# Sixteen coefficients per edge and their rounding remainder computed by GpSimd in place of VectorE

### What is the reference?

```python
bx = linear_basis(edge_attr[:, 0], 4)      # [E, 4]
by = linear_basis(edge_attr[:, 1], 4)      # [E, 4]
t = (bx[:, :, None] * by[:, None, :]).reshape(-1, 16)
for k in range(16):
    msg = msg + t[:, k, None] * (x_j @ w_flat[k])
out = jax.ops.segment_sum(msg, row, num_segments=12500)
```

### Which lines change?

The product and the remainder become GpSimd instructions. The product of turn t+1 stands behind GpSimd's loads of slot 2 of turn t, the remainder behind those of slot 3. `prepare` keeps the one-hot `oh8` on VectorE, with a semaphore of its own, `places_made`. The first block of GpSimd's loads is taken out of its loop. In the path for far edges one wait in layer 1 is split.

```diff
+            def coefficients(turn, t):
+
+                of_turn = slice(t * TURN, (t + 1) * TURN)
+                if not (isinstance(turn, int) and turn == 0):
+                    pool.wait_ge(t_rest, turn)
+                if not (isinstance(turn, int) and turn < 2):
+                    pool.wait_ge(t_ready, turn * SLOTS - (SLOTS - 2))
+                pool.sem_inc(coefs_settled, 1)
+                nc.gpsimd.tensor_tensor(coef0[:, :, :].rearrange("p t (u v) -> p t u v", v=NB),
+                                        hats[:, 0, of_turn, :].unsqueeze(3).to_broadcast([P, TURN, NB, NB]),
+                                        hats[:, 1, of_turn, :].unsqueeze(2).to_broadcast([P, TURN, NB, NB]), ALU.mult).then_inc(coef_made, 1)
+
+            def rest_of_t(turn, third):
+
+                pool.wait_ge(t_first, turn + 1)
+                pool.sem_inc(coefs_settled, 1)
+                nc.gpsimd.tensor_tensor(t_parts[:, third, 1, :, :], coef0[:, :, :], t_parts[:, third, 0, :, :],
+                                        ALU.subtract).then_inc(t_rest, 1)
+
             def load_turns(b):
...
+                    if s == 2:
+                        if t == BT - 1:
+                            pool.wait_ge(hats_ready, b + 2)
+                        coefficients(b * BT + (t + 1), (t + 1) % BT)
+                    if s == 3:
+                        rest_of_t(b * BT + (t + 1), THIRD[(t + 1) % BT])
+
+            pool.wait_ge(hats_ready, 1)
+            coefficients(0, 0)
+            rest_of_t(0, 0)
+            load_turns(0)
+            with pool.Fori(0, LAST) as k:
+                load_turns(k + 1)
...
                 if b is not None:
                     act.wait_ge(coef_made, b * BT + BT)
+                    act.wait_ge(places_made, b * BT + BT)
...
             def widen_near(b, sl):
-                act.wait_ge(coef_made, b * BT + (t + 1))
+                act.wait_ge(places_made, b * BT + (t + 1))
...
             def prepare(t, third):
                 turn = slice(t * TURN, (t + 1) * TURN)
-                nc.vector.tensor_tensor(coef0[:, :, :].rearrange("p t (u v) -> p t u v", v=NB),
-                                        hats[:, 0, turn, :].unsqueeze(3).to_broadcast([P, TURN, NB, NB]),
-                                        hats[:, 1, turn, :].unsqueeze(2).to_broadcast([P, TURN, NB, NB]), ALU.mult)
                 nc.vector.tensor_tensor(oh8[:, third, :, :], near16[:, turn].unsqueeze(2).to_broadcast([P, TURN, LO]),
-                                        iota_lo[:, :].unsqueeze(1).to_broadcast([P, TURN, LO]), ALU.is_equal).then_inc(coef_made, 1)
-
-            def rest_of_t(turn, third):
-
-                dve.wait_ge(t_first, turn + 1)
-                nc.vector.tensor_tensor(t_parts[:, third, 1, :, :], coef0[:, :, :], t_parts[:, third, 0, :, :],
-                                        ALU.subtract).then_inc(t_rest, 1)
+                                        iota_lo[:, :].unsqueeze(1).to_broadcast([P, TURN, LO]), ALU.is_equal).then_inc(places_made, 1)
...
             def between_layers():
                 dve.wait_ge(acc_done, 1)
+                dve.wait_ge(t_rest, NBLOCKS * BT + 1)
```

More of the change, by code:

```diff
@@ L293, in build @@
         keys_made, dst_made, order_ready, order_stored = sem("keys_made"), sem("dst_made"), sem("order_ready"), sem("order_stored")
+        places_made, coefs_settled = sem("places_made"), sem("coefs_settled")
         sort_step, block_step, chain_step = sem("sort_step"), sem("block_step"), sem("chain_step")
@@ L567, in load_turns @@
                                             p_rows[ds(node, LO), :].rearrange("n (k c) -> (n k) c", c=PARTS * F)).then_inc(h_here[s], 16)
-            with pool.Fori(0, NBLOCKS) as b:
-                load_turns(b)
+                    if s == 2:
[10 more added lines that the diff above has]
+                load_turns(k + 1)
             pool.wait_ge(h_stored, 16)
@@ L1109, in edge_block @@
                         prepare((t + 1) % BT, THIRD[(t + 1) % BT])
-                    if s == 3:
-                        rest_of_t(b * BT + (t + 1), THIRD[(t + 1) % BT])
                     if s == 1 and t > 0:
@@ L1146, in _ @@
             prepare(0, 0)
-            rest_of_t(0, 0)
             edge_block(0)
@@ L1426, in _ @@
                         dve.wait_ge(rows_here, b * (16 * BT) + (16 * t + 16))
-                        for k in range(4):
+                        for k in range(3):
                             dve.wait_ge(attrs_here[k], b * (16 * BT) + (16 * t + 16))
-                        dve.sem_inc(left_made, 4)
+                        dve.sem_inc(left_made, 3)
                         dve.sem_inc(matched, 2)
+                        dve.wait_ge(attrs_here[3], b * (16 * BT) + (16 * t + 16))
+                        dve.sem_inc(left_made, 1)
                         with dve.Fori(0, TURN) as j:
```

### Where does the old version spend its time?

One profiled execution on the slowest core, in us unless ns is written; L12 is line 12 of the kernel. 1 busy time (PEld: TensorE's weight loads), 2 busy tenths in 40 slices (PEclk: granted clock), 3 DMA queues, 4 the chain that ended last, 5 costly groups with the idle time before them and its releaser, 6 DMA issues.

```text
span 6252.6 us, 172677 instructions
## 1 busy us (share of the span) xinstructions
PE 5258.8 (84%) x48276; PEld 4169.5 (67%) x48276; DVE 5154.6 (82%) x14310; ACT 2098.5 (34%) x3908; POOL 3341.7 (53%) x4417
## 2 busy tenths in 40 slices
PE   4687888788878887888787899898998998999997
PEld 3465666566656665666565777777777777777776
DVE  6798999899989998999997777777777777777775
ACT  4566666666666666666651000000000000000000
POOL 1333333333333333333323777777777777777775
PEclk8798999999989998999998888898898888988987
DMA  3322222222222222222211222212122222122221
GB/s 110 53 45 49 47 47 45 49 47 46 46 49 46 46 46 48 46 46 46 47 29 23 27 27 27 27 25 29 25 27 28 27 27 27 25 29 25 27 28 20
DMA packets 880499, 239.74 MB, mean 38 GB/s; under 512 B 769371, under 2 KB 856034, under 8 KB 879362
## 3 DMA queue, kind: packets, MB, share of 16 engines
q0 software_dynamic: 142800, 131.36, 12.9%
q1 hardware_dynamic: 736562, 94.65, 9.7%
HBM read 208.64 MB, written 16.95 MB: 36 GB/s over the span
## 4 chain that ended last, share of the span: by engine, by line
PE 42%; DVE 26%; issue 16%; POOL 7%; ACT 4%; DVEq 2%; SPq 1%; DMA 1%; ACTq 0%; POOLq 0%
PE acc L1652 15%; PE acc L1534 10%; DVE space L1048 8%; POOL late L581 7%; PE acc L1666 6%; DVE space L1040 4%; PE ps_o L1673 3%; PE ps_s L1684 3%; DVE space L1020 3%; DVE g L1289 2%; PE ps_s L1491 2%; DVE g L1026 1%; ACT g L655 1%; DVE late L1066 1%; PE ps_s L1520 1%
## 5 line engine op out<-in xcount | busy, mean ns | idle before, releaser
L581 POOL DMA_INDIRECT late<-h_rows,ids x2250 | 2150.7, 956 | 830.1 <-issue 655.7
L1534 PE MATMUL acc<-space 125*128 125x391 f16 (+46 forms) x15350 | 2066.9, 280 | 251.6 <-DVE space L1048 247.2
L1652 PE MATMUL acc<-w_bd,g 128*128 128x256 f16 x11375 | 1594.3, 308 | 187.1 <-DVE late L1306 80.3
L1534 PEld LDWEIGHTS acc<-space 125*128 125x128 f16 x15350 | 1229.5, 99 | 697.7 <-DVE space L1048 324.1
L566 POOL DMA_DIRECT2D late<-p_rows x1250 | 735.6, 588 | 1684.4 <-issue 1322.1
L1652 PEld LDWEIGHTS acc<-w_bd,g 128*128 128x128 f16 x11375 | 1249.0, 112 | 469.5 <-issue 129.6
L675 ACT CAST space<-ps_s 128x512 f16<-128x512 f32 x1875 | 954.6, 515 | 963.4 <-PE ps_s L1491 882.9
L1048 DVE TENSOR_SCALAR space<-iota_hi,late 125x772 f16<-125x772 f16 (+59 forms) x3200 | 992.5, 381 | 8.5 <-PE acc L1534 7.3
L1491 PE MATMUL ps_s<-g,space 128*128 128x128 f16 x6250 | 703.0, 231 | 242.6 <-DVE g L1026 161.2
L1289 DVE TENSOR_SCALAR g<-late,p_hi 128x384 f16<-128x384 f16 (+1 forms) x3250 | 899.5, 351 | 0.0
L1666 PE MATMUL acc<-late 128*119 128x17 f32 x6250 | 724.2, 259 | 116.9 <-DMA late<-h_rows,ids 113.8
(11 more groups left out here) (153 smaller groups left out, 3611.6 us busy)
## 6 DMA issues: line engine op xcount, KB each, us to landing
space<-order_rows POOLq DMA_DIRECT2D x625, 160.0 KB, 3.4
late<-h_rows,ids POOLq DMA_INDIRECT x2250
late<-p_rows SPq DMA_DIRECT2D x1875, 8.0 KB, 1.9
late<-src_rows SPq DMA_DIRECT2D x125, 224.0 KB
late<-p_rows POOLq DMA_DIRECT2D x1250, 8.0 KB, 2.1
late<-in_edge_attr SPq DMA_DIRECT2D x375, 48.0 KB
p_rows<-g SPq DMA_DIRECT2D x26, 512.0 KB, 2.6
late<-in_edge_attr SPq DMA_DIRECT2D x125, 56.0 KB
```

Of the source, the lines that this page charges most:

```text
L581: nc.gpsimd.indirect_dma_start(out=feats[:, j, 0:F], out_offset=None, in_=h_rows, in_offset=bass.IndirectOffsetOnAxis(ap=ids[:, t, j:j + 1 ...
L1534: last = nc.tensor.matmul(acc[:, bank, at:at + n], lhs[0:BTILES, g % KRING, q, r - KSTART[g], :], oh_hi[0:BTILES, r % OH_RING, off:off + n ...
L1652: last = nc.tensor.matmul(ps_f[m % 2][:, j * PARTS * P:(j + 1) * PARTS * P], ohT[:, c, at:at + P], h_tab[:, c, :, :, :].rearrange("p l q f ...
```

### How long did it take before?

| | |
|---|---|
| median of three runs | 6251.99 us (6249.98 to 6252.18) |
| profiled execution, time | 6254.28 us |
| profiled execution, span | 6252.6 us |
| TensorE busy | 5258.8 us (84%) |
| VectorE busy | 5154.6 us (82%) |
| ScalarE busy | 2098.5 us (34%) |
| GpSimd busy | 3341.7 us (53%) |

### What was predicted before the run?

Layer 0 was taken as bound by VectorE. Per turn a 2.0 us stall against 1.14 us saved loses 0.85 x 125 = 106 us; 15 us at block beginnings are added: 6370 us, range 6220 to 6470.

### Did it help?

New time over old: 1.0606, so slower.

The changed kernel takes 6629.17 us (6624.56 to 6637.98, four runs) against 6250.98 us: a ratio of 1.0606, interval 1.0593 to 1.062, or 378 us lost. The profiled execution has a span of 6629.0 us.

A forecast was written before the change was run, and what follows sets the result against it.

The forecast's parts named there:

- The main cause: Layer 0, slot 4's order load: GpSimd's remainder waits for ScalarE's cast before it, losing the four-slot lead once per turn.
- VectorE's stall: Before slot 4's comparison in each turn: VectorE waits 2.0 us for the order load, against 1.14 us saved.
- the beginnings of the blocks: Where a block begins, GpSimd fetches tile bases before the first order load, with the lead gone: 15 us added.
- GpSimd's time from the end of the cast to the issue of the load: Slot 3: cast ends at 2005.38, remainder assumed 1.2 us on GpSimd, slot 4's order load issued near 2006.9.
- The end of the cast: Slot 3 in one turn's trace: VectorE's products end at 2004.20, ScalarE's cast at 2005.38.
- The next comparison: Slot 4's comparison, in one turn's trace: starts at 2008.89, or 2008.32 without the remainder; load lands near 2010.3.
- the 142 us saved: Product and remainder leave VectorE: 1.14 us in each of 125 turns, 142 us if nothing takes their place.
- The strongest case that it named against itself: Remainder no slower on GpSimd, load late by a microsecond, partly absorbed by VectorE's waits: 6200 us; chance of faster 0.17.
- The coefficients made in slot 2: Made on GpSimd in slot 2, needed in slot 3: early, as GpSimd gets there sooner than VectorE did.
- The moved wait of the path for far edges: In the path for far edges, which isn't taken: the moved wait costs nothing.

### Why was the prediction right in its cause and wrong in its size?

**The main cause was foreseen, and the runs show it.** The prediction said that GpSimd, which issues each slot's order load four slots ahead, loses that lead once per turn, because the remainder stands in its program before the load of slot 4 and waits for ScalarE's cast in slot 3. Measured: slot 4's load was issued 18.3 us before its comparison in the old kernel and 3.5 us before it in the changed one (medians of 125 turns), and VectorE idles 445.4 us before the comparisons that need such loads (10.1 us before the change), the load's 3.4 us unchanged. With the remainder moved behind the loads of slot 4 and nothing else, the kernel took 6308.56 us: 321 of the 378 us were back. With the old kernel and only the wait added, it took 6460.34 us, 208 us more than before.

**The size was the step that failed.** The prediction put VectorE's stall at 2.0 us per turn, and 15 us more for the beginnings of the blocks. Before slot 4's comparison the stall is 384.5 / 125 = 3.08 us per turn, 135 us more in all. The terms:

- GpSimd's time from the end of the cast to the issue of the load, put at 1.5 us (1.2 for the remainder, an assumption, and 0.3 not accounted for). Its mean is 2.25 us over the turns between 1000 and 1800 us, because the remainder takes 2.0 us in the changed kernel; at 0.75 us x 125 this is 94 us. The operation is not that slow in itself: with the product left on VectorE the same remainder took 1.18 us, and 1.06 us behind the loads of slot 4.
- The end of the cast, read from one turn as 1.18 us after slot 3's spreading. In the changed kernel the mean is 1.63 us, 0.45 us x 125 = 56 us more. The product's move does this: the mean is 1.63 us too with the product alone on GpSimd, and 1.24 us in the old kernel.
- The next comparison was placed well, 4.12 us after the end of slot 3's spreading against 4.15 us measured, but by luck. The turn that was read was one of the longest (4.78 us between the starts of slot 3's and slot 4's spreading, where 32 turns of the old trace have a mean of 4.41), and in the changed kernel the longer fp16 operations made up for it. The load then lands about 1.63 + 2.25 + 3.4 = 7.3 us after slot 3's spreading, 3.1 us after slot 4's, and 3.1 us is the mean gap in the trace.
- The blocks' beginnings, put at 15 us. The first comparisons of the blocks idle 43.5 us. 20.2 us of these the profile puts down to issue and not to the load, and their cause is open.

**A term was missing: what GpSimd's operations do to VectorE's.** The prediction counted the 142 us saved in full. VectorE's work did fall by 143.0 us, but its busy time rose by 24.2 us, so 167 us came back in its other operations, 120 us of them in three groups of fp16 operations: the spreading, the comparisons and the one-hot rows. The rest is spread thin, and not all of it need be GpSimd's doing: the old kernel with only the wait added has 15.7 us more busy time of VectorE, with none of these groups over 1 us longer. With the product alone on GpSimd the exchange is plain: 71.4 us taken off, 70.1 us added to the comparisons and one-hot rows, 6257.84 us against 6252. With the remainder alone on GpSimd, behind the loads of slot 4, it is 71.6 us taken off and 82.4 us added to the one-hot rows, 6255.78 us against 6252.5. With both operations on GpSimd and the remainder behind the loads of slot 4 the change still gains nothing: 6308.56 us.

**The sum, with what the runs measured:** 445 - 10 us of waiting before the comparison, less 143 us of work moved, plus 167 us in its other operations, is 459 us. The measured loss is 378. Some 80 us are given back by waits of VectorE that became shorter or vanished: before the scatter's products and the spreading they fell from 246 to 197 us, 18 us before its remainder are gone, and the two longest waits of layer 1 fell from 626 to 613 us. The prediction took none of its stall to be absorbed. The strongest case that it named against itself, 6200 us, rested on a remainder no slower on GpSimd than on VectorE and a load late by a microsecond; the remainder took 2.0 us against 0.57, and the load came 3.1 us late.

**Small terms.** The coefficients made in slot 2 were no hindrance: the product alone on GpSimd cost 5 us, and the comparison waited 6.3 us in all. The moved wait of the path for far edges shows nowhere: what follows layer 0's last comparison took 3013 us, against 3017 before.

**What stays open.** That both operations together cost more than each alone is shown (with the remainder behind the loads of slot 4, 56 us against 3 and 5), and so is the remainder's time of 2.03 against 1.06 us. Of the 56 us, 36.1 us are idle time before the blocks' first comparisons, in most of them after their load had landed; why VectorE waits there is not known. That the remainder's time comes from VectorE's phase against the cast is read from the timelines, not tried: no run shifted the remainder by half a microsecond and left all else.

### What carries over to other kernels?

An engine that issues transfers ahead of time must not be given a wait on the present: look at what stands behind a new instruction in its queue, not only at what the instruction takes. Moving the remainder, with its wait, behind one more prefetch made 6629 us into 6309. Then ask whether the engine that is relieved and the one that takes the work get in each other's way. An operation of 0.57 us taken off VectorE bought nothing here, because GpSimd's 0.96 us beside VectorE's fp16 operations cost it the same 0.57. And a stall that is the difference of two times should be read from many turns, since one turn differed from the mean by 0.4 us, a fifth of the stall that was forecast; here another effect happened to cancel it.

### What did the runs show of the hardware?

GpSimd's two-input operations and VectorE's fp16 operations hinder each other, and some rows show one waiting for the other. In the kernel with the remainder behind slot 4's loads, VectorE and GpSimd:

```profile
1085.38 2.96 POOL L567 TENSOR_TENSOR late<-late 128x400 f16<-128x400 f32 x1 [8.25 <-ACT late L679]
...
1086.66 0.88 DVE L1042 TENSOR_TENSOR space<-g,late 128x640 f16<-128x640 f16 x2
1087.46 1.06 DVE L1048 TENSOR_SCALAR g<-space,iota_row 128x640 f16<-128x640 f16 x1
```

The remainder's shortest time in that run is 0.936 us. Here it is on record for 2.96 us, and ends at 1088.34, about 0.8 us after VectorE's spreading ended at 1087.54; the comparison that follows the spreading takes 1.06 us instead of 0.38 and ends at 1088.52, just behind the remainder. The Trainium skill, "SBUF — State Buffer", section "SBUF: two separate sides", says that VectorE (in its two-port modes, or with two SBUF inputs against a GpSimd operation that reads SBUF) and GpSimd take a shared pair of ports in an exclusive lock: whichever starts first holds it for the whole instruction, and the other blocks entirely. The trace agrees for the comparison, which became 0.68 us longer. Between back-to-back VectorE instructions, however, the turn did not always pass to GpSimd: as the rows read, this remainder sat through the rest of five one-hot operations (1.65 us for all five) and two spreadings, while with the product left on VectorE it went ahead among the five, took 1.17 us and lengthened them to 2.34 us.

The Trainium skill, "GPSIMD Engine Reference", section "3.1 Elementwise — side-by-side cycle accounting", measures 4497 ns for a two-input operation over 2048 fp32 elements per partition. An estimate in proportion for 400 elements is 0.88 us; the product's shortest time in the changed kernel is 0.886 us, its median 0.908.

From the end of a cast on another engine to the issue of GpSimd's waiting load the trace has 0.80 us (1000.20 to 1001.00 in the old kernel with only the wait added). In the changed kernel GpSimd's remainder starts 0.19 us after the cast (1039.34 to 1039.53), and the load follows the remainder at once.
